# Softmax division moved from the probabilities to the value product, with the inverse sums sent through DRAM

**Profile.** How to read it: one execution, slowest core, us unless ns; L and a number is a source line. 1 busy time by engine, 2 the same in 40 slices (tenths; PEclk the granted TensorE clock), 3 DMA queues, 4 the chain that set the end, 5 groups by cost and what they waited for, 6 DMA issues and landing times.

```text
span 176.1 us, 3050 instructions; the slowest of 8 cores (174.3 to 176.1 us)
## 1 busy us (share of the span) xinstructions
PE 161.6 (92%) x999; PEld 137.9 (78%) x999; DVE 149.4 (85%) x319; ACT 123.4 (70%) x328; POOL 139.6 (79%) x151
## 2 busy tenths in 40 slices
PE   6999399698699799999999999999999999999992
PEld 2468388586577698888998899889987998997891
DVE  3736198997999989999999999999999996788741
ACT  2227179578868486879797879787978785786550
POOL 6860058869999899999999999999999999994050
PEclk9999969999999999999999999999999999999999
DMA  2799958999969226538999455505002400150001
GB/s 59 212 233 289 318 150 233 295 314 338 371 187 330 81 30 269 182 118 229 250 319 309 121 208 164 197 13 225 4 0 32 208 6 0 15 223 0 4 0 60
DMA packets 12517, 29.03 MB, mean 165 GB/s; under 512 B 852, under 2 KB 5206, under 8 KB 11478
## 3 DMA queue, kind: packets, MB, share of 16 engines
q1 hardware_dynamic: 10704, 22.55, 40.4%
q0 software_dynamic: 1792, 6.29, 12.1%
q10 hardware_dynamic: 6, 0.00, 0.0%
HBM read 27.53 MB, written 1.31 MB: 164 GB/s over the span
## 4 chain that ended last, share of the span: by engine, by line
PE 43%; DVE 34%; DMA 11%; issue 5%; POOL 3%; ACT 2%; DVEq 0%; POOLq 0%
DMA w_raw<-qkv_w_t 7%; DVE probs L864 5%; DVE pT_lo L876 5%; DVE w_lo L846 4%; DVE w_lo L840 4%; DVE wo_lo L851 4%; DMA probs<-adapter_w_t,adapter_at 3%; PE ps_late L1179 3%; PE ps_scores L1163 3%; PE ps_early L1217 3%; PE ps_late L1181 3%; PE ps_late L1180 3%; DVE kT_lo L942 3%; PE ps_early L1244 3%; PE ps_out L1284 3%
## 5 line engine op out<-in xcount | busy, mean ns | idle before, releaser
L420 POOL TENSOR_SCALAR probs<-probs,row_inv 128x640 f32<-128x640 f32 x32 | 36.5, 1143 | 2.2 <-DVE row_inv L872 2.0
L593 ACT ACTIVATE probs<-probs,lowest 128x640 f32<-128x640 f32 x32 | 26.6, 833 | 10.3 <-DVE lowest L864 10.3
L1179 PE MATMUL ps_late<-w_lo,yT_hi 128*128 128x256 f32 x88 | 26.0, 296 | 2.7 <-DVE w_lo L840 2.2
L864 DVE CUSTOM_DVE_ANT_0 probs<-ps_scores,mask,rstd 128x640 f32<-128x640 f32 x28 | 24.5, 875 | 3.8 <-PE ps_scores L1163 2.8
L414 POOL TENSOR_TENSOR wo_lo<-wo_raw,wo_hi 128x512 fp32r<-128x512 f32 x16 | 20.7, 1302 | 8.7 <-ACT wo_hi L588 8.7
L1180 PE MATMUL ps_late<-w_hi,yT_hi 128*128 128x256 f32 x88 | 24.9, 283 | 0.0
L1181 PE MATMUL ps_late<-w_hi,yT_lo 128*128 128x256 f32 x88 | 24.8, 282 | 0.0
L570 ACT ACTIVATE w_hi<-w_raw 128x512 fp32r<-128x512 f32 (+1 forms) x36 | 18.7, 584 | 4.1 <-DMA w_raw<-qkv_w_t 4.1
L840 DVE TENSOR_TENSOR w_lo<-w_raw,w_hi 128x512 fp32r<-128x512 f32 (+1 forms) x24 | 17.8, 787 | 3.7 <-ACT w_hi L570 3.7
L588 ACT ACTIVATE wo_hi<-wo_raw 128x512 fp32r<-128x512 f32 x32 | 19.0, 632 | 2.8 <-PE ps_out L1288 2.8
L851 DVE TENSOR_TENSOR wo_lo<-wo_raw,wo_hi 128x512 fp32r<-128x512 f32 x16 | 19.7, 1242 | 1.2 <-ACT wo_hi L588 1.2
(11 more groups left out here) (177 smaller groups left out, 475.8 us busy)
## 6 DMA issues: line engine op xcount, KB each, us to landing
wo_raw<-out_w_t SPq DMA_DIRECT2D x8, 1024.0 KB, 6.0
w_raw<-qkv_w_t SPq DMA_DIRECT2D x7, 1024.0 KB, 11.1
w_raw<-qkv_w_t SPq DMA_DIRECT2D x8, 512.0 KB, 9.2
w_raw<-qkv_w_t POOLq DMA_DIRECT2D x2, 512.0 KB, 8.5
kt_turned<-kt_raw SPq DMA_DIRECT2D x1, 1024.0 KB, 4.6
probs<-x_t SPq DMA_DIRECT2D x1, 256.0 KB, 4.0
out<-out_sb SPq DMA_DIRECT2D x2, 128.0 KB, 1.8
kv_raw<-kv_cache,kv_at POOLq DMA_INDIRECT x8, 8.9
```

Of the source, the lines that this page charges most:

```text
L420: pool.tensor_scalar(row, row, row_inv[:, n % 2, h:h + 1], 1.0, ALU.mult, ALU.mult).then_inc(normed, 1)
L593: act.activation(row, row, ACT.Exp, bias=lowest[:, n % 2, h:h + 1], scale=-1.0, accum_out=row_sum[:, n % 2, h:h + 1]).then_inc(exp_done, 1)
L864: dve.tensor_tensor_reduce(probs[:, s, h, :].rearrange("p (j k) -> p j k", j=2), score_banks(n, h)[:, :, 0:KHALF], mask[:, :].rearrange("p ...
L1179: pe.matmul(psum, yT_hi[:, c, :], w_lo[:, c, columns], start=(c == 0), stop=False)
```

**Old kernel.**

- time, median of 3: 177.06 us
- span of the profiled execution, slowest core: 176.1 us (cores 174.3 to 176.1)
- TensorE busy: 161.6 us (92%)
- VectorE busy: 149.4 us (85%)
- GpSimd busy: 139.6 us (79%)
- ScalarE busy: 123.4 us (70%)
- GpSimd normalisation, L420, 128x640: 32 times, mean 1143 ns, 36.5 us
- output weight's low part on VectorE, L851, 128x512: 16 times, mean 1242 ns; in the step shown 1.65 and 0.93 us
- output weight's low part on GpSimd, L414, 128x512: 16 times, mean 1302 ns
- chain that ended last: PE 43%, DVE 34%, DMA 11%, issue 5%, POOL 3%, ACT 2%

**Task.**

```python
y = x + x @ adapter[id].T
q, k, v = y @ Wq.T, y @ Wk.T, y @ Wv.T            # q and k: RMS norm, then rotary positions
k_all, v_all = concat(cached, new)                # 640 keys
probs = softmax(where(valid, q @ k_all.T * scale, -1e30))
out = y + (probs @ v_all) @ Wo.T                  # float32 throughout
```

**Patch.** The probabilities are left as exponentials. The four inverse row sums of a group are taken in one reciprocal, stored to DRAM in (head, query) order, and loaded back spread over all 128 partitions. VectorE multiplies the value product by them as it reads it from PSUM, into `o_scaled` (the memory of `yT`, then unused). ScalarE copies the high part from there, and GpSimd takes the low part. One of VectorE's two output-weight subtractions per step goes to GpSimd, except in the last group, whose low parts of the outputs stay on VectorE.

```diff
@@ -188,6 +194,8 @@
+        inv_all = sb("inv_all", [P, QPG * SEQ])
+        o_scaled = yT[:, :, :].rearrange("p c s -> p (c s)")
...
+        inv_rows = nc.dram_tensor("inv_rows", [GROUPS, QPG * SEQ], F32, kind="Internal").ap()
@@ sync @@
+            def store_inverses(n):
+                sp.wait_ge(inv_done, n + 1)
+                sp.dma_start(inv_rows[n].rearrange("(h q) -> q h", h=QPG), row_inv[:, n % 2, :],
+                             allow_slow_non_contiguous=True).then_inc(inv_stored, 16)
+            def spread_inverses(n):
+                sp.wait_ge(inv_stored, 16 * (n + 1))
+                if n >= 1:
+                    sp.wait_ge(scaled, n)
+                sp.dma_start(inv_all[:, :], inv_rows[n].partition_broadcast(P)).then_inc(inv_loaded, 16)
...
-            for g in range(3, GROUPS + 3):
-                if g - 3 >= 2:
+            for g in range(3, GROUPS + 4):
+                n = g - 4
+                if n >= 0:
+                    store_inverses(n)
+                if 2 <= g - 3 < GROUPS:
                     load_wo(g - 3)
+                if n >= 0:
+                    spread_inverses(n)
@@ gpsimd @@
-            def normalise(n, h):
-                pool.wait_ge(inv_done, QPG * n + h + 1)
-                row = probs[:, n % 2, h, :]
-                pool.tensor_scalar(row, row, row_inv[:, n % 2, h:h + 1], 1.0, ALU.mult, ALU.mult).then_inc(normed, 1)
+            def outputs_low(p):
+                pool.wait_ge(oT_hi_done, O_PIECES * (p + 1))
+                low, high = (oT[:, :, :].rearrange("p h s -> p (h s)") for oT in (oT_lo, oT_hi))
+                pool.tensor_tensor(low, o_scaled, high.bitcast(F32), ALU.subtract).then_inc(oT_lo_done, 1)
...
                 if cur:
                     cached_v_low(n)
-                    normalise(n, 2)
-                    normalise(n, 3)
+                if prev:
+                    outputs_low(p)
@@ scalar, outputs_high @@
-                    act.wait_ge(pv_done, KC * (p + 1) + (KC * half if p == LAST else 0))
+                    act.wait_ge(scaled, p + 1 + (half if p == LAST else 0))
                     act.activation(oT_hi[:, half * HPO:(half + 1) * HPO, :].rearrange("p h s -> p (h s)"),
-                                   pv_bank(p, half)[0], ACT.Copy).then_inc(oT_hi_done, 1)
+                                   o_scaled[:, half * HPO * SEQ:(half + 1) * HPO * SEQ], ACT.Copy).then_inc(oT_hi_done, 1)
@@ vector @@
-            def invert(n, h):
-                dve.wait_ge(exp_done, QPG * n + h + 1)
+            def invert(n):
+                dve.wait_ge(exp_done, QPG * (n + 1))
                 s = n % 2
-                dve.reciprocal(row_inv[:, s, h:h + 1], row_sum[:, s, h:h + 1]).then_inc(inv_done, 1)
+                dve.reciprocal(row_inv[:, s, :], row_sum[:, s, :]).then_inc(inv_done, 1)
...
+            def scale_outputs(p, half=None):
+                bank_pv, columns = pv_bank(p, half)
+                dve.wait_ge(inv_loaded, 16 * (p + 1))
+                dve.wait_ge(pv_done, KC * (p + 1) + (KC * half if p == LAST else 0))
+                if p >= 1:
+                    dve.wait_ge(oT_lo_done, p)
+                dve.tensor_tensor(o_scaled[:, columns], bank_pv, inv_all[:, columns], ALU.mult).then_inc(scaled, 1)
@@ vector, step @@
-                    wo_low(p, 1)
...
                 if cur:
                     shift(n, 3)
                 if prev:
-                    outputs_low(p)
+                    scale_outputs(p)
                 if nxt and m > 0:
                     keys_low(m)
                     for i in range(len(q_banks(m))):
                         queries_low(m, i)
                 if cur:
-                    invert(n, 3)
+                    invert(n)
@@ tensor @@
                 if c == 0:
-                    pe.wait_ge(normed, QPG * (p + 1))
+                    pe.wait_ge(exp_done, QPG * (p + 1))
...
-                        pe.wait_ge(oT_lo_done, p)
+                        pe.wait_ge(scaled, p)
@@ constants @@
-KT_GATHERS = {1: (1, 1, 0, 1), 2: (1,)}
+KT_GATHERS = {1: (1, 1, 0, 0, 1), 2: (1,)}
-WO_DVE = 2
+WO_DVE, WO_DVE_LAST = 1, 2
```

More of the change, by code:

```diff
@@ L137, in turn_bank, with wo_dve, wo_pool_before @@
             return ps_turn[c % 2]
+        def wo_dve(p):
+            return WO_DVE_LAST if p == LAST else WO_DVE
+        def wo_pool_before(p):
+            return (QPG - WO_DVE) * p
         def wq_pieces(g):
@@ L306, in adapter_paged_attention @@
         inv_done = sem("inv_done")
-        normed = sem("normed")
+        inv_stored = sem("inv_stored")
+        inv_loaded = sem("inv_loaded")
+        scaled = sem("scaled")
         p_turned = sem("p_turned")
@@ L477, in first_scores @@
                 inverse_rms_k(1)
-                normalise(0, 0)
                 rope_sum_k(1)
-                normalise(0, 1)
                 rope_sum_q(1, 0)
@@ L484, in first_scores @@
                 inverse_rms_q(1)
-                normalise(0, 2)
-                normalise(0, 3)
                 gather_kv(1, range(3, CC))
@@ L496, in last_scores @@
                     wo_low(LAST - 1, h)
-                for h in range(QPG):
-                    normalise(LAST, h)
+                outputs_low(LAST - 1)
             def last_values():
-                for h in range(WO_DVE, QPG):
+                for h in range(WO_DVE_LAST, QPG):
                     wo_low(LAST, h)
@@ L516, in step @@
                     gather_kt(n, 0)
-                if cur:
-                    normalise(n, 0)
                 if nxt:
@@ L524, in step @@
                         gather_kt(n, 1 + h - WO_DVE)
-                if cur:
-                    normalise(n, 1)
                 if nxt and m > 0:
@@ L877, in probs_low, with last_outputs_low @@
                                   ).then_inc(pT_lo_done, 1)
[L879 to L885, removed]
+            def scale_outputs(p, half=None):
[5 more added lines that the diff above has]
+                dve.tensor_tensor(o_scaled[:, columns], bank_pv, inv_all[:, columns], ALU.mult).then_inc(scaled, 1)
+            def last_outputs_low(half):
+                dve.wait_ge(oT_hi_done, O_PIECES * LAST + half + 1)
+                _, columns = pv_bank(LAST, half)
+                low, high = (oT[:, :, :].rearrange("p h s -> p (h s)")[:, columns] for oT in (oT_lo, oT_hi))
+                dve.tensor_tensor(low, o_scaled[:, columns], high.bitcast(F32), ALU.subtract).then_inc(oT_lo_done, 1)
             def rope_q(m, j):
@@ L958, in first_scores @@
                     wq_low(1, c)
-                invert(0, 0)
                 shift(0, 1)
@@ L962, in first_scores @@
                 rope_k(1)
-                invert(0, 1)
                 shift(0, 2)
@@ L967, in first_scores @@
                 rope_q(1, 1)
-                invert(0, 2)
                 keys_low(1)
@@ L971, in first_scores @@
                 wkv_low(2, 0)
-                invert(0, 3)
                 wkv_low(2, 1)
+                invert(0)
             def first_rotations():
@@ L997, in last_scores @@
                 shift(LAST, 2)
-                invert(LAST, 0)
                 probs_low(p, 2)
-                invert(LAST, 1)
                 shift(LAST, 3)
-                invert(LAST, 2)
                 probs_low(p, 3)
-                invert(LAST, 3)
                 probs_low(p, 4)
+                invert(LAST)
                 for h in range(WO_DVE):
                     wo_low(p, h)
-                outputs_low(p)
+                scale_outputs(p)
             def last_values():
@@ L1012, in last_values @@
                     probs_low(LAST, c)
-                for h in range(WO_DVE):
+                for h in range(WO_DVE_LAST):
                     wo_low(LAST, h)
-                outputs_low(LAST)
+                scale_outputs(LAST, 0)
+                scale_outputs(LAST, 1)
+                for half in range(O_PIECES):
+                    last_outputs_low(half)
                 dve.wait_ge(y_kept, 1)
@@ L1044, in step @@
                     wo_low(p, 0)
-                if cur:
-                    invert(n, 0)
                 if nxt and m > 0:
@@ L1058, in step @@
                 if cur:
-                    invert(n, 1)
-                if cur:
                     shift(n, 2)
@@ L1063, in step @@
                     probs_low(p, 2)
-                    wo_low(p, 1)
                 if w and m > 0:
                     wkv_low(m + 1, 0)
-                if cur:
-                    invert(n, 2)
                 if nxt and m > 0:
@@ L1279, in project_out @@
                         pe.wait_ge(oT_hi_done, O_PIECES * p + h // HPO + 1)
-                    if h < WO_DVE:
+                    if h < wo_dve(p):
                         pe.wait_ge(wo_lo_dve, WO_DVE * p + h + 1)
                     else:
-                        pe.wait_ge(wo_lo_pool, WO_POOL * p + h - WO_DVE + 1)
+                        pe.wait_ge(wo_lo_pool, wo_pool_before(p) + h - wo_dve(p) + 1)
```

**Outcome.** The kernel takes 301.05 us (median of 4 runs, 296.97 to 304.67) where the kernel before took 177.05. By the mean of these two, 298.2 us, the kernel is 121 us slower.

A forecast was written before the change was run, and what follows sets the result against it. TensorE was taken to set the pace in the middle steps, with VectorE nearly as full. From 177.1 us, +5.2 for six steps, -1.2 ahead of the first full step and +0.4 at the end gave 181.5 us, range 177.8 to 184.5.

The forecast's parts named there:

- the last term of the sum: At the kernel's end, the multiply and the trip of the last sums through DRAM add perhaps 0.4 us.
- TensorE's stand before the output projection: Each middle step: TensorE waits about 1.6 us for the fourth head's pass, the multiply and ScalarE's first half.
- What a step gives back: Each middle step: 0.41 us wait for the queries' low part and perhaps 0.2 of smaller gaps, leaving about +1.0 us.
- The gain ahead of the first full step: Before the first full step: without GpSimd's normalisation in the chain and the work behind it, 1.2 us less.
- The lighter engines as a way to a faster kernel: Rival: lighter VectorE and GpSimd give back over 1.6 us a step, about 174.5 us; faster by over 1%: chance 0.09.
- the six steps: Six steps at about +1.0 us each, two still turning cached keys and hiding 0.44 of it: about +5.2 us.

**Why the prediction was wrong.**

The prediction said 181.5 us, with 177.8 to 184.5. The kernel takes 301.05 us.

**The main cause.** Each group's 512 inverse sums go to DRAM as 512 writes of 4 bytes next to each other, and their completion comes 14 to 25 us after the store is issued, on the slowest core (9 to 25 us on all eight). The last one took 22.3 us, and for 15 of them no packet of it moved. With the same 512 writes placed 512 bytes apart, and the load pointed at another array, the last store took 1.8 us and the kernel 189.7 us; placed 64 bytes apart, the store took 2.2 us. With 128 writes of 16 bytes into the same 2 KB it took 2.1 us, so it takes both, many small writes and little room between them. Of the 121 us, 108.5 lie between the changed kernel and the one with the writes 512 bytes apart. Most of that is the crowding of the writes; by an estimate the other array may account for 17 us of it (8 loads of 5.4 in place of 7.5 us). The Trainium skill, DMA: Bandwidth & Descriptors, gives a read-modify-write below 512 bytes (section Specifications). The runs agree that such writes can be dear, but the threshold doesn't show here: 4-byte writes were cheap as soon as 64 bytes lay between them. That neighbours wait for each other's read-modify-write is an inference; the runs show the effect of the distance, not the mechanism.

**The step that failed** is the last term of the sum: "the trip of the last sums through DRAM add perhaps 0.4". It was a guess with no row behind it, and it took for granted that the trips of the other groups were hidden. The store and load took 24.4 us between two groups (16.2 + 8.2), where the step leaves 15.0 us from a reciprocal to the next multiply (measured with no store and no load). What doesn't fit stops VectorE, and the loop is then the trip and 4.2 us: 28.7 us a step in place of 19.2 without the trip. At the end the trip stands alone, 22.3 + 4.4 us. The kernel before has no store of 4-byte runs, so nothing there could price it, and a range of 7 us left no place for that.

**TensorE's stand before the output projection** (1.6 us a step forecast) was right. With store and load left out and a constant in their place, TensorE's matmul waited 1.55 us in the middle steps, just where that was forecast, behind the fourth head's pass, the multiply and the copy.

**What a step gives back** (0.41 us for a wait that goes away and 0.2 of small gaps, so that +1.0 us a step is left) was wrong. With no store and no load the middle step was 19.17 us against 17.65, longer by 1.5, the whole wait. The 0.41 us was the idle time of a weight load, which overlaps the matmuls; TensorE's matmuls themselves were idle for only 0.18 us of the 17.65 (busy 17.47), so there were no 0.6 us to give back. Over the six steps the growth came to 6.5 us against 5.2 forecast.

**The gain ahead of the first full step** (1.2 us forecast from GpSimd's normalisation leaving the chain) is not refuted. With no store and no load, the first pass over group 1's scores began at 43.42 us on the core shown and before at 43.39, which is no gain; but by the means of the eight cores it began at 41.6 against 42.5, and the first output projection reached its last products at 60.1 against 61.6. The cores of one execution lie 2 to 3 us apart there, so this fits the forecast without showing its size, or that the normalisation was the reason.

**The lighter engines as a way to a faster kernel** (174.5 us, named as the strongest way to the other side) gave nothing. VectorE's busy time fell from 149.4 to 139.9 us and GpSimd's from 139.6 to 124.3 in the kernel without the trip, and it was still 6.6 us slower.

**The sum as measured**: 6.6 us for the engines' order (183.6 against 177.05), 6.0 for the trip with well-placed writes (189.7), and 108.5 from there to the changed kernel (298.2). The first two rest on one run each at nearly full clock. Without its DRAM term the forecast was 181.1 us, 2.5 short of 183.6.

**What to carry to other kernels.**

A store of a few bytes from each partition into neighbouring DRAM addresses can be the slowest thing in a kernel though it moves 2 KB: give each write a stretch of its own (64 bytes were enough here), or bring the row together on the chip first. Not waiting for it didn't hide it here, since transfers issued behind it completed late too. And before moving an operation to where it touches fewer elements, read what now stands between the last matmul of a product and its next reader: a pass, a multiply and half a copy of 0.8, 0.7 and 0.4 us made TensorE wait 1.55 us a step here, and the step grew by as much. And an idle time of weight loads is nothing that a step can give back: ask how long the matmuls themselves are idle.

**What the runs showed that was not expected.**

The DMA rows of a slow store can be empty. Its packets were over by 266 us, and the completion came at 281.4; DMA share and rates alone would say that the queue was free. The wait list of SyncE has it (time in all, times, longest):

```profile
SPq L364 <- DMA inv_rows<-row_inv: 139.7, 8, 24.7
```

(L364 is the load, which waits for the store.) With the writes 512 bytes apart the same line reads 26.5 us for 8 stores, 9.3 the longest.

Standing for a trip also costs TensorE its clock. From 139.70 to 146.60 of the changed kernel it does nothing, and the granted clock in the windows answer is 0.50, the 1.2 GHz level. The output projection that follows such a wait runs at 0.43 us from one matmul to the next, where it took 0.23 before, and its first-product matmuls average 650 ns, against 413 in the middle steps before. It isn't on the loop that sets the step, so it adds little: TensorE holds 4% of the chain.
